# A two-layer interaction network on one core: six edits to the order of an already pipelined loop

## The chip, the cores and the metric

The kernel runs on one core of a Trainium2 chip. A core has a matrix engine (TensorE; in the profile PE for its matmuls and PEld for its weight loads), VectorE (DVE), ScalarE (ACT), GpSimd (POOL), and SyncE (SP), which here issues all transfers. Each engine works through its own list of instructions in order; semaphores make one wait for another. The metric is the device time in microseconds (us) of one execution.

## The reference

```python
# inputs (512, 40, 32); two layers, K = 32, F0 = 40, 200 outputs each
res = inputs
for wq, wk, wv, cw in params:
    x0_wk = inputs * wk
    x0_wv = inputs * wv
    xi_wq = res * wq
    phi = einsum('bfk,bgk->bkfg', x0_wk, xi_wq)
    alpha = softmax(phi, axis=2)                   # over f, 40 values
    x = alpha * transpose(x0_wv, (0, 2, 1))[:, :, :, None]
    x = x.reshape(B, K, -1)                        # (f, g): 40*40, then 40*200
    out = einsum('bkc,cj->bjk', x, cw[0])
    outs.append(out); res = out
return concatenate(outs, axis=1).sum(axis=-1)      # sum over k
```

Layer 0 has 40 x 40 arguments for each pair (b, k), layer 1 has 40 x 200. Layer 1's output is summed over k, so the kernel sums its weighted softmax over k first and multiplies by cw1 once for each b, at the end.

## The kernel before, in words

A tile is four values of b, with their 32 k: 128 rows. There are 128 tiles. Layer 1's arguments of a tile have another layout: two halves (h = 0, 1), each with ten chunks of 128 x 400. A chunk is the product of a matrix with a's parts on diagonals (`a_diag`) and q's parts (`q_st`), all bfloat16; a and q are cut into bfloat16 parts so that the product comes out in float32, and both go through memory to change their layout.

What happens to tile t, engine by engine, with layer 0 three to five tiles ahead in the same lists:

- GpSimd (line 668 on): layer 0's small products (L630), its arguments (`args0`, L638 and L642, each 128 x 1600), its weighting by the reciprocal and by v (`weight0`, L660 and L662), layer 1's v matrix (`build_v`, L621), and the remainders of a (`a_rows`, L648 and L655), for two tiles at once, in tiles of even t.
- ScalarE (line 559 on): the exponential of each chunk (L508), the exponential of layer 0 (`exp0`, L513), copies of layer 0's transposes (L519) and its output (`out_copy`, L523), the sum over k of layer 0 (`ks_copy`, L529), the casts of q (L539 to L544) and of a (L550), and the copy of z (`z_copy`, L557).
- VectorE (line 774 on): the reciprocal of layer 1's sums and its cutting into three bfloat16 parts (L757 to L767), four normalisations of a quarter of the tile each (L772), q's product, maximum and three differences (`q_stage`, L743 to L752), layer 0's bound of the arguments (L715 to L723), the bounds of a (L708, L709, even t), layer 0's sum and reciprocal (L727, L733).
- TensorE (line 399 on): the argument chunks (L320), the sums over f (L336), the spread of the reciprocal's parts over the rows (L347, into `psB`, six matmuls for each quarter), the weighted sum over k (`ksum`, L362 and L367), layer 0's transposes (L381), its product with cw0 (L389, a pair of records for each 200 columns) and its sum over k (`l0_ksum`, L395).
- SyncE (line 242 on): in each tile 16 loads of a, two loads of q, the stores of z, of layer 0's output and of q's parts, and for odd t of a's parts.

Chunks go through three PSUM banks in turn. `ARG_BANK` says which bank a chunk takes, `ARG_BACK` how many chunks back its bank was last used; TensorE waits until that chunk's exponential is done (line 317 on). The sums of a half wait for all ten exponentials of it. In TensorE's list chunks stand between the other work: in h = 0 chunks 0, 1, `l0_ksum`, chunk 2, sums and ksum of the half before, chunks 3 to 5, transposes, spread of quarter 0, chunk 6, the last transposes (for which ScalarE must have copied the first ones out of the same banks), chunk 7, and products between the rest, with the spread of quarter 1 ahead of chunk 9; in h = 1 chunks 0 to 2, sums, ksum, spread of quarter 2, chunks 3 to 5, products and chunks in turn, and last the spread of quarter 3. A spread waits for all four steps of the reciprocal and for the normalisation before it, which reads the same bank.

Every engine writes tiles -6 to 3 and 122 to 129 out one by one, and runs tiles 4 to 121 as a loop of 59 passes, two tiles each (`tiles_of`, line 172). The order is written by hand; nothing plans it. After the loop the sums z are loaded back, transposed and multiplied by cw1.

## Time and profile before

| | |
|---|---|
| time, median of 3 runs | 2842.98 us (2840.89 to 2847.33) |
| time of the profiled execution | 2851.44 us |
| its span, from the first to the last instruction | 2849.5 us |
| mean granted clock of TensorE | 0.984 |
| TensorE matmuls / weight loads busy | 2702.4 (95%) / 2206.9 us (77%) |
| VectorE / ScalarE / GpSimd busy | 2107.5 (74%) / 1877.5 (66%) / 1899.0 us (67%) |

Times in the profile are microseconds from the span's start. A row of the timeline is one instruction, or several of one line that follow each other, with its start and how long it lasted; what stands in brackets is how long the engine stood idle ahead of it and what ended that. Matmuls overlap in the engine, so a matmul's row reaches beyond the start of the next.

### The profile page before, as it was taken

The page shows a single profiled execution, that of the slowest core. Times are in us where ns is not written, and L with a number is a line of the kernel's source. Part 1 is how long each engine was busy: PE and PEld are TensorE (multiplying, and loading weights), DVE is VectorE, ACT ScalarE, POOL GpSimd, SP SyncE. Part 2 cuts the span into 40 slices and gives each one's busy share as a digit, 9 for nine tenths or more (in the row PEclk, how much of TensorE's full clock was granted, in tenths as well). Part 3 has the DMA queues.
Part 4 walks back from the last instruction along what each step waited for, and adds up shares of the span by engine and source line. Part 5 has one row for each costly group of instructions (what it writes and reads, how often), then busy time and mean ns, then how long its engine had stood idle before and what let it go on. Part 6 is the DMA issues. An engine that isn't in the chain of part 4 may idle for free.

```text
span 2849.5 us, 103040 instructions
## 1 busy us (share of the span) xinstructions
PE 2702.4 (95%) x34688; PEld 2206.9 (77%) x34688; DVE 2107.5 (74%) x2697; ACT 1877.5 (66%) x4353; POOL 1899.0 (67%) x1353
## 2 busy tenths in 40 slices
PE   3899999999999999999999999999999999999679
PEld 3678787878777878787787778787878787887479
DVE  4678887888777878787878778787878787876500
ACT  2677777776767676767676767676777777775322
POOL 6777777777777777777777776767676767673000
PEclk8999999999999999999999999999999999999889
DMA  5222222222222222222222222222222222223494
GB/s 155 67 57 54 54 54 55 54 54 53 56 53 54 53 55 54 57 50 57 52 59 48 60 49 60 48 61 48 61 47 61 48 61 47 60 54 85 89 168 86
DMA packets 418487, 177.96 MB, mean 62 GB/s; under 512 B 338771, under 2 KB 417683, under 8 KB 417811
## 3 DMA queue, kind: packets, MB, share of 16 engines
q1 hardware_dynamic: 418442, 177.34, 27.5%
q8 instruction: 31, 0.51, 0.1%
q14 instruction: 14, 0.11, 0.0%
HBM read 96.39 MB, written 80.77 MB: 62 GB/s over the span
## 4 chain that ended last, share of the span: by engine, by line
PE 80%; ACT 8%; issue 6%; SPq 2%; DMA 2%; DVE 1%; POOL 1%; ACTq 0%; DVEq 0%; POOLq 0%
PE psM L389 18%; PE psS L336 16%; PE psA L320 14%; PE psZ L362 12%; PE psB L347 8%; ACT E L508 5%; ACT y0T L519 3%; PE psZ L482 3%; PE psM L381 3%; PE psZ L367 3%; PE psM L395 2%; PE psM L492 1%; DMA cw_sb<-cw 1%; SPq L270 1%; SPq L213 1%
## 5 line engine op out<-in xcount | busy, mean ns | idle before, releaser
L508 ACT ACTIVATE E<-psA 128x400 f32<-128x400 f32 x2560 | 1174.2, 507 | 527.0 <-PE psA L320 513.0
L772 DVE TENSOR_TENSOR E<-E,psB 128x2000 f32<-128x2000 f32 x512 | 1138.3, 2223 | 360.9 <-PE psB L347 360.9
L320 PE MATMUL psA<-q_st,a_diag 128*128 128x200 bf16 x5120 | 746.7, 252 | 24.0 <-ACT E L508 13.6
L389 PE MATMUL psM<-cw_sb,y0T 124*128 124x200 f32 (+1 forms) x3328 | 732.9, 341 | 0.0
L660 POOL TENSOR_TENSOR arg<-arg,rec 128x1600 f32<-128x1600 f32 x128 | 368.5, 2879 | 452.3 <-DVE rec L733 452.3
L320 PEld LDWEIGHTS psA<-q_st,a_diag 128*128 128x128 bf16 x5120 | 510.2, 119 | 158.2 <-ACT E L508 65.4
L389 PEld LDWEIGHTS psM<-cw_sb,y0T 124*128 124x128 f32 (+1 forms) x3328 | 534.5, 192 | 0.3 <-ACT y0T L519 0.2
L336 PE MATMUL psS<-E,ones_f 128*32 128x200 f32 x10240 | 491.1, 337 | 0.1
L662 POOL TENSOR_TENSOR arg<-arg,s 128x1600 f32<-128x1600 f32 x128 | 467.4, 3651 | 10.0
L336 PEld LDWEIGHTS psS<-E,ones_f 128*32 128x32 f32 x10240 | 306.6, 110 | 122.2 <-issue 0.6
L362 PE MATMUL psZ<-E,v_st 128*32 128x200 f32 x8192 | 396.1, 334 | 5.0 <-DVE E L772 5.0
L642 POOL TENSOR_TENSOR arg<-arg,m 128x1600 f32<-128x1600 f32 x128 | 368.7, 2881 | 21.4 <-POOL arg L638 20.2
L347 PE MATMUL psB<-r_part,bck 128*128 128x200 bf16 x3072 | 352.2, 251 | 26.9 <-DVE E L772 11.1
L638 POOL TENSOR_TENSOR arg<-s 128x1600 f32<-128x1600 f32 x128 | 369.6, 2888 | 0.1
L347 PEld LDWEIGHTS psB<-r_part,bck 128*128 128x128 bf16 x3072 | 245.6, 98 | 128.7 <-issue 94.5
L362 PEld LDWEIGHTS psZ<-E,v_st 128*32 128x32 f32 x8192 | 266.2, 110 | 88.4 <-DVE E L772 6.6
L381 PE MATMUL psM<-ident,arg 128*124 128x128 f32 (+1 forms) x1664 | 257.1, 282 | 63.8 <-DMA cw_sb<-cw 31.3
L727 DVE TENSOR_REDUCE sum<-arg 128x40 f32<-128x1600 f32 x128 | 232.9, 1820 | 85.7 <-ACT arg L513 85.7
L519 ACT COPY y0T<-psM 124x512 f32<-124x512 f32 (+1 forms) x512 | 248.7, 521 | 64.5 <-PE psM L381 64.4
L621 POOL TENSOR_TENSOR v_st<-big,wv_mask 128x256 f32<-128x256 f32 (+1 forms) x512 | 220.9, 464 | 59.3 <-PE psZ L367 59.3
L381 PEld LDWEIGHTS psM<-ident,arg 128*124 128x124 f32 (+1 forms) x1664 | 186.8, 141 | 94.1 <-ACT y0T L519 39.0
L757 DVE RECIPROCAL psS<-psS 128x200 f32<-128x200 f32 x128 | 181.3, 1417 | 59.7 <-PE psS L336 59.7
(47 smaller groups left out, 1971.9 us busy)
## 6 DMA issues: line engine op xcount, KB each, us to landing
q_st<-q_parts SPq DMA_DIRECT2D x256, 200.0 KB, 3.6
a_diag<-a_parts SPq DMA_DIRECT2D x2048, 3.8 KB
q_parts<-q_out SPq DMA_DIRECT2D x128, 250.0 KB, 2.0
E<-z_dram SPq DMA_DIRECT2D x16, 1000.0 KB, 12.3
q_parts<-q_out SPq DMA_DIRECT2D x128, 100.0 KB, 2.0
z_dram<-zS SPq DMA_DIRECT2D x512, 25.0 KB, 1.6
z_dram<-zS SPq DMA_DIRECT2D x512, 12.5 KB, 1.4
q_parts<-q_out SPq DMA_DIRECT2D x128, 50.0 KB, 1.8
```

Of the source, the lines that this page charges most:

```text
L320: mm = nc.tensor.matmul(psA[:, bank, j * G:(j + 1) * G], a_diag[:, s, u, :, fa], q_st[:, s, u, :], start=True, stop=True)
L336: mm = nc.tensor.matmul(psS[32 * ul:32 * ul + 32, 0:G], ones_f[:, h], E[:, e, fa, ul * G:(ul + 1) * G], start=h == 0 and fa == 0, stop=h = ...
L347: mm = nc.tensor.matmul(psB[:, j * G:(j + 1) * G], bck[:, h, 2 * p + j, :], r_part[:, n, :], start=n == 0, stop=n == 2)
L362: nc.tensor.matmul(psZ[32 * fa:32 * fa + 32, a * G:(a + 1) * G], v_st[:, s, unit(h, ul), fa, :], E[:, e, fa, ul * G:(ul + 1) * G], start=h ...
L381: mm = nc.tensor.transpose(psM[0:n, bank, (c - lo) * P:(c - lo + 1) * P], arg0[:, s_of[0], c * CH0:c * CH0 + n], ident[:])
L389: mm = nc.tensor.matmul(psM[:, 0, 0:J], y0T[0:n, c, :], cw0_sb[0:n, c, :], start=i == 0, stop=i == NCH0 - 1)
L508: nc.scalar.activation(E[:, e, c // 2, (c % 2) * 2 * G:(c % 2 + 1) * 2 * G], psA[:, ARG_BANK[c], 0:2 * G], ACT.Exp).then_inc(exp_done, 1)
L638: nc.gpsimd.tensor_tensor(a3, s0[:, s, 0].unsqueeze(2).to_broadcast((P, F, F)), s0[:, s, 1].unsqueeze(1).to_broadcast((P, F, F)), ALU.mult ...
L642: nc.gpsimd.tensor_tensor(a3, a3, m0[:].unsqueeze(2).to_broadcast((P, F, F)), ALU.subtract).then_inc(arg0_done, 1)
L660: nc.gpsimd.tensor_tensor(a3, a3, rec0[:].unsqueeze(2).to_broadcast((P, F, F)), ALU.mult).then_inc(norm0_done, 1)
L662: nc.gpsimd.tensor_tensor(a3, a3, s0[:, s, 2].unsqueeze(1).to_broadcast((P, F, F)), ALU.mult).then_inc(y0_done, 1)
L772: v.tensor_tensor(x, x, psB[:, 0:2 * G].unsqueeze(1).to_broadcast((P, FA, 2 * G)), ALU.mult).then_inc(norm_done, 1)
```

## The change

1. **TensorE's loop turned.** A new `turned_tiles_of` cuts a tile's list ahead of chunk 7 of h = 1. A pass of the loop is now: the end of tile t, the main part of tile t + 1, its end, the main part of tile t + 2.
2. **Spread by parts.** The loop over the reciprocal's three parts is the outer one, and the wait for the reciprocal's steps is split: one step for the first part, three for the second, four for the third, in the first spread of a tile only. The spread of quarter 3 moves from behind chunk 9 to ahead of chunk 8, behind product 9 to 11. Chunk 7 of h = 0 moves between the third and the fourth group of transposes.
3. **Argument banks.** `ARG_BANK` and `ARG_BACK` change.
4. **z copied by VectorE**, behind the reciprocal's parts, instead of by ScalarE behind chunk 7 of h = 0.
5. **q differences on GpSimd**: the three subtractions move from VectorE to GpSimd (`q_diff`), one behind `build_v`, two ahead of `weight0`, with a semaphore of their own. In tiles of even t the second remainder of a moves behind `weight0`, the third to the next tile.
6. **Layer 0's exponential first**: `exp0` moves ahead of chunks 0 to 2 of h = 1. The casts of a follow the new order of the remainders.

```diff
-ARG_BANK = [0, 1, 2, 0, 1, 2, 0, 1, 2, 1]
-ARG_BACK = [4, 2, 4, 3, 3, 3, 3, 3, 3, 2]
+ARG_BANK = [0, 1, 2, 1, 0, 2, 1, 0, 1, 2]
+ARG_BACK = [3, 3, 3, 2, 4, 3, 3, 3, 2, 4]
+        def turned_tiles_of(engine, body, between):
+            body(FIRST, FIRST % 2, 0)
+            for t in range(FIRST, LOOP0):
+                body(t, t % 2, 1)
+                between(t)
+                body(t + 1, (t + 1) % 2, 0)
+            with engine.Fori(LOOP0 // 2, LOOP1 // 2) as pair:
+                for s in range(2):
+                    body(pair * 2 + s, s, 1)
+                    body(pair * 2 + s + 1, 1 - s, 0)
...
 @@ TensorE: spread
-                pe.wait_ge(part_step, 4 * (t + 1))
-                for j in range(2):
-                    for n in range(3):
+                for n in range(3):
+                    if h == 0 and p == 0:
+                        pe.wait_ge(part_step, 4 * t + (1, 3, 4)[n])
+                    for j in range(2):
                         mm = nc.tensor.matmul(psB[:, j * G:(j + 1) * G], bck[:, h, 2 * p + j, :], r_part[:, n, :],
-                                              start=n == 0, stop=n == 2)
+                                              start=n == 0 and j == 0, stop=n == 2, skip_group_check=True)
...
 @@ TensorE: the end of a tile
+                    def last_chunks():
+                        chunks(7)
+                        if live(T):
+                            l0_product(T, 9, 11)
+                        if live(t - 1):
+                            spread(t - 1, 1, 1)
+                        chunks(8)
+                        if live(T):
+                            l0_product(T, 11, NCH0)
+                        chunks(9)
+                    if h == end == 1:
+                        last_chunks()
+                    if end:
+                        continue
...
                             l0_transpose(T, 2)
+                        chunks(7)
+                        if live(T):
                             l0_transpose(T, 3)
-                        chunks(7)
...
 @@ ScalarE: body
+                    if h == 1 and live(t + 4):
+                        exp0(t + 4, s)
                     chunks(0, 1, 2)
...
                         chunks(7)
-                        if live(t - 2):
-                            z_copy(t - 2, s)
                         if s == 1 and live(t + 3):
-                            a_casts(t + 3, 2)
+                            a_casts(t + 3, 1)
                         chunks(8, 9)
...
-                        if live(t + 4):
-                            exp0(t + 4, s)
                         if s == 0 and live(t + 4):
                             a_casts(t + 4, 0)
-                        chunks(3, 4, 5, 6, 7)
-                        if s == 0 and live(t + 4):
-                            a_casts(t + 4, 1)
-                        chunks(8)
+                        if s == 1 and live(t + 3):
+                            a_casts(t + 3, 2)
+                        chunks(3, 4, 5, 6, 7, 8)
...
 @@ GpSimd: body
                     build_v(t, s)
-                if s == 0 and live(t + 4):
-                    a_rows(t + 4, 1)
+                if live(t + 2):
+                    q_diff(t + 2, s, 0)
+                if s == 1 and live(t + 3):
+                    a_rows(t + 3, 2)
+                if live(t + 2):
+                    q_diff(t + 2, s, 1)
                 if live(t + 4):
                     weight0(t + 4, s)
                 if s == 0 and live(t + 4):
-                    a_rows(t + 4, 2)
+                    a_rows(t + 4, 1)
...
+            def q_diff(T, s, step):
+                q, m, r = (qf[:, n, :] for n in range(3))
+                if step == 0:
+                    pool.wait_ge(q_casts, Q_CASTS * T + 1)
+                    nc.gpsimd.tensor_tensor(r, q, q_out[:, s, 2, :], ALU.subtract).then_inc(q_diffs, 1)
+                else:
+                    pool.wait_ge(q_casts, Q_CASTS * T + 4)
+                    nc.gpsimd.tensor_tensor(q_out[:, s, 1, :], m, q_out[:, s, 0, :], ALU.subtract).then_inc(q_diffs, 1)
+                    nc.gpsimd.tensor_tensor(q_out[:, s, 4, :], r, q_out[:, s, 3, :], ALU.subtract).then_inc(q_diffs, 1)
...
 @@ VectorE: body
                     reciprocal(t - 1)
+                if live(t - 2):
+                    z_copy(t - 2, s)
+                if r:
                     normalise(t - 1, 0, 0, 2 * (1 - s))
                     normalise(t - 1, 0, 1, 2 * (1 - s))
                 if live(t + 2):
-                    q_stage(t + 2, s, 1)
+                    q_max(t + 2)
...
-                if live(t + 2):
-                    q_stage(t + 2, s, 2)
```

## Rows read from the trace of the kernel before

**Rows 1.** The page: busy us (share of the span) x instructions, by engine.
```profile
PE 2702.4 (95%) x34688; PEld 2206.9 (77%) x34688; DVE 2107.5 (74%) x2697; ACT 1877.5 (66%) x4353; POOL 1899.0 (67%) x1353
```

**Rows 2.** Waits: engine, line, whom it waited for; us in total, times, longest.
```profile
POOL arg L660 <- DVE rec L733: 452.3, 128, 12.0
...
PEld psB L347 <- issue: 94.5, 256, 2.8
...
PEld psA L320 <- ACT E L508: 65.4, 202, 0.7
```

**Rows 3.** Timeline, an odd tile's end and the jump: start, duration, engine, line.
```profile
1416.86 0.86 PE L389 MATMUL psM<-cw_sb,y0T 124*128 124x200 f32 x4
...
1417.76 0.33 ACT L523 COPY o<-psM 128x200 f32<-128x200 f32 x1 [0.20 <-PE psM L389]
1417.85 0.46 PEld L347 LDWEIGHTS psB<-r_part,bck 128*128 128x128 bf16 x6 [0.17 <-DVE E L772]
...
1418.69 0.54 PE L320 MATMUL psA<-q_st,a_diag 128*128 128x200 bf16 x4 [0.15 <-ACT E L508]
```

**Rows 4.** Timeline, an even tile's end, where nothing jumps.
```profile
1438.30 0.69 PE L347 MATMUL psB<-r_part,bck 128*128 128x200 bf16 x6
...
1438.82 0.54 PE L320 MATMUL psA<-q_st,a_diag 128*128 128x200 bf16 x4
```

**Rows 5.** The loop's line: ns min/median/max, first and last start us.
```profile
L178 PEldq COMPARE_BRANCH  x59: 76/208/251, 199.8 to 2555.0; - x59
```

**Rows 6.** Timeline, the transposes of an odd tile.
```profile
1403.32 1.04 PE L381 MATMUL psM<-ident,arg 128*124 128x128 f32 x8
...
1403.95 0.37 DVE L767 TENSOR_TENSOR r_part<-psS,r_part 128x200 bf16<-128x200 f32 x1
...
1404.34 1.10 ACT L519 COPY y0T<-psM 124x512 f32<-124x512 f32 x2
1404.44 0.46 PEld L347 LDWEIGHTS psB<-r_part,bck 128*128 128x128 bf16 x6 [0.33 <-issue]
...
1405.17 2.24 DVE L772 TENSOR_TENSOR E<-E,psB 128x2000 f32<-128x2000 f32 x1 [0.85 <-PE psB L347]
...
1405.49 0.42 PEld L381 LDWEIGHTS psM<-ident,arg 128*124 128x124 f32 x4 [0.29 <-ACT y0T L519]
...
1405.75 0.26 ACT L519 COPY y0T<-psM 112x128 f32<-112x128 f32 x1
...
1406.07 0.64 PEld L389 LDWEIGHTS psM<-cw_sb,y0T 124*128 124x128 f32 x4
```

**Rows 7.** Timeline, the middle of that tile, between its two halves.
```profile
1408.62 1.91 ACT L508 ACTIVATE E<-psA 128x400 f32<-128x400 f32 x4 [0.50 <-PE psA L320]
...
1409.17 0.33 PEld L320 LDWEIGHTS psA<-q_st,a_diag 128*128 128x128 bf16 x4 [0.27 <-ACT E L508]
```

**Rows 8.** Timeline, the second half of an even tile.
```profile
1428.94 1.73 POOL L621 TENSOR_TENSOR v_st<-big,wv_mask 128x256 f32<-128x256 f32 x4
...
1431.06 0.42 DVE L747 SCALAR_TENSOR_TENSOR qf<-qf,amn 128x200 f32<-128x200 f32 x1
...
1431.67 0.19 DVE L715 TENSOR_REDUCE s0m<-s 128x1 f32<-128x40 f32 x1
...
1432.82 0.36 DVE L751 TENSOR_TENSOR q_out<-qf,q_out 128x200 bf16<-128x200 f32 x1
...
1433.88 1.82 DVE L727 TENSOR_REDUCE sum<-arg 128x40 f32<-128x1600 f32 x1 [0.43 <-ACT arg L513]
...
1436.06 2.18 DVE L772 TENSOR_TENSOR E<-E,psB 128x2000 f32<-128x2000 f32 x1
...
1436.42 0.87 PE L389 MATMUL psM<-cw_sb,y0T 124*128 124x200 f32 x4
```

**Rows 9.** Timeline near the program's start, of VectorE and of GpSimd.
```profile
43.02 3.71 DVE L747 SCALAR_TENSOR_TENSOR qf<-qf,amn 128x200 f32<-128x200 f32 x1
...
42.62 3.88 POOL L662 TENSOR_TENSOR arg<-arg,s 128x1600 f32<-128x1600 f32 x1
```

More of the change, by code:

```diff
@@ L170, in cin_kernel @@
         block = ctx.enter_context(nc.Block())
+        def turned_tiles_of(engine, body, between):
[8 more added lines that the diff above has]
+                    body(pair * 2 + s + 1, 1 - s, 0)
+            for t in range(LOOP1, END):
+                body(t, t % 2, 1)
+                between(t)
+                if t + 1 < END:
+                    body(t + 1, (t + 1) % 2, 0)
         def tiles_of(engine, body, between=None):
@@ L397, in _, with body @@
             s_of = [0]
-            def body(t, s):
+            def body(t, s, end):
                 T = t + 3
@@ L454, in body @@
                             l0_product(T, 7, 9)
-                        chunks(7)
-                        if live(T):
-                            l0_product(T, 9, 11)
-                        chunks(8)
-                        if live(T):
-                            l0_product(T, 11, NCH0)
-                        chunks(9)
-                        if live(t - 1):
-                            spread(t - 1, 1, 1)
             def between(t):
@@ L733, in recip0, with q_product, q_max @@
                 v.reciprocal(rec0[:], sum0[:]).then_inc(recip0_done, 1)
-            def q_stage(T, s, step):
-                q, m, r = (qf[:, n, :] for n in range(3))
-                at, casts = Q_STEPS * T, Q_CASTS * T
-                if step == 0:
-                    dve.wait_ge(misc_used, MISC * T + 5)
-                    if pos(T):
-                        dve.wait_ge(q_casts, casts)
-                    v.tensor_tensor(q, psM[:, 0, 0:J], w(4, G), ALU.mult).then_inc(q_steps, 1)
-                elif step == 1:
-                    dve.wait_ge(q_casts, casts + 2)
-                    dve.wait_ge(a_max, 2 * (T // 2 + 1))
-                    v.scalar_tensor_tensor(out=m, in0=q, scalar=amn[:, bass.ds(T, 1)], in1=m, op0=ALU.mult, op1=ALU.max).then_inc(q_steps, 1)
-                    v.tensor_tensor(r, q, q_out[:, s, 2, :], ALU.subtract).then_inc(q_steps, 1)
-                else:
-                    dve.wait_ge(q_casts, casts + 4)
-                    v.tensor_tensor(q_out[:, s, 1, :], m, q_out[:, s, 0, :], ALU.subtract).then_inc(q_steps, 1)
-                    v.tensor_tensor(q_out[:, s, 4, :], r, q_out[:, s, 3, :], ALU.subtract).then_inc(q_steps, 1)
+            def q_product(T):
+                if pos(T):
+                    dve.wait_ge(q_casts, Q_CASTS * T)
+                    dve.wait_ge(q_diffs, Q_DIFFS * T)
+                dve.wait_ge(misc_used, MISC * T + 5)
+                v.tensor_tensor(qf[:, 0, :], psM[:, 0, 0:J], w(4, G), ALU.mult).then_inc(q_steps, 1)
+            def q_max(T):
+                q, m = qf[:, 0, :], qf[:, 1, :]
+                dve.wait_ge(q_casts, Q_CASTS * T + 2)
+                dve.wait_ge(a_max, 2 * (T // 2 + 1))
+                v.scalar_tensor_tensor(out=m, in0=q, scalar=amn[:, bass.ds(T, 1)], in1=m, op0=ALU.mult, op1=ALU.max).then_inc(q_steps, 1)
             def reciprocal(t):
```

26 lines of the change are left out of this document (14 added, 12 removed).

## The prediction

> **What bounds the kernel now.** I first read the busy shares: TensorE's matmuls cover 2702.4 of 2849.5 us, the other three compute engines at most 74% each [rows 1]. So a tile lasts as long as TensorE's own list of work, plus whatever it stands still. A busy share hides short standstills, because a matmul's row is longer than the distance to the next one. So next I read the waits and looked only at those of TensorE's matmuls and weight loads (PEld): 94.5 us ahead of the spread's loads (L347), put down to "issue", and 65.4 us of argument loads (L320) on ScalarE's exponentials [rows 2]. GpSimd, by contrast, waits 452.3 us for VectorE's reciprocal: it has about 3.5 us to spare in each of the 128 tiles [rows 2]. Last I read the timeline of one pair of tiles in the loop. The reader should subtract starts there, not add durations: six bf16 matmuls of 200 columns run 0.52 us start to start [rows 4], and any longer distance is a stall. The standing still is in five places, each a few tenths of a microsecond, and each comes again in every tile or pair. These are what the change touches.
>
> **The change part by part.** Place by place, for the tile (128 of them) or the pair (59 loop passes).
>
> 1. TensorE's loop turned. At the end of an even tile the spread starts at 1438.30 and the next argument chunk at 1438.82: 0.52 us [rows 4]. At the end of an odd one, where the loop jumps, 1417.85 to 1418.69: 0.84 us [rows 3]. So the jump costs 0.32 us a pair. The jump itself takes 208 ns on TensorE's sequencer [rows 5]; behind it come the loop's counter and the three waits of a new tile, and ahead of it only the spread, whose loads had just been held up by a wait [rows 3], so little work was queued. After the change the jump stands behind four f32 products (0.70 us start to start), which wait for nothing, and ahead of one argument chunk with one wait. I take 0.30 of the 0.32: 59 x 0.30 = 17.7 us. Bounds: nothing, to 18.9.
>
> 2. Spread by parts, and a chunk put between the last two transposes. Eight transposes start at 1403.32 and last 0.88 as loads do, so the spread could start at 1404.20; it starts at 1404.45, behind the last part of the reciprocal (1403.95 + 0.37) [rows 6]. By parts it starts on time, since only its last third needs the last part, at 1404.54. But that gains hardly anything, as ScalarE decides what follows: its copies of the transposes end at 1404.34 + 1.10 = 1405.44, the last transposes' load follows at 1405.49, the third copy ends at 1405.75 + 0.26 = 1406.01, and the product's load stands at 1406.07, its matmul at 1406.15 [rows 6]. ScalarE's chain begins with exponentials that this change doesn't move. The product now comes right behind the transposes and can start at some 1406.09: 0.06 us a tile, 128 x 0.06 = 8 us. Bounds: nothing, to 0.57 a tile if both stalls (0.28 and 0.29) went, 73 us.
>
> 3. Argument banks in another order. At the half of the tile chunk 1 needs the bank that chunk 9, two chunks back, has just filled; the exponential of 9 ends at 1408.62 + 0.50 = 1409.12, and the loads stand still 0.27 until 1409.17; chunk 2 follows a chunk later, at 1409.38 [rows 7]. In the new order only chunk 2 needs chunk 9's bank. The exponential of 9 ends 0.06 earlier (place 2), and chunk 2 starts at 1409.12, with the 0.03 of a stopped queue 1409.15: 0.23 earlier, of which 0.17 is this place's: 128 x 0.17 = 21.8 us. Bounds: 0.10 to 0.27.
>
> 4. The spread ahead of chunks 8 and 9, and what frees VectorE for it. Now it waits 0.17 on the loads, 0.12 in matmul starts, for the third normalise [rows 3]. Moved, it is wanted behind the product that starts at 1436.42 in the even tile, so at 1437.12, minus the 0.23 gained by then: 1436.89 [rows 8]. VectorE must be done by then. The layer-0 exponential moves ahead of the second half's chunks and takes away the 0.43 us wait before the sum; the q differences leave VectorE. From the max of q at 1431.06 it is 0.61 to L715, the first difference's 0.28 of it by my estimate; the second difference stands at 1432.82, and there the sum comes up. So the sum starts at 1432.82 - 0.28 - 0.06 (place 2) = 1432.48 instead of 1433.88, and the normalise at 1434.66 instead of 1436.06; it ends at 1436.84 [rows 8]. The load can follow some 0.05 later, at 1436.89, its place in the list being 0.05 to 0.09 ahead of the matmul's: 0.04 us of stall in the even tile, none in the odd (the bounds of a (L708, L709) aren't taken there). Gain 0.08 and 0.12, mean 0.10: 12.8 us. Bounds: 0.12, to a loss of 0.5 (second rival).
>
> 5. What loses its cover. The copy of the layer-0 output (L523) starts 0.90 after the last product starts, 1417.76 against 1416.86, and takes 0.33 [rows 3]. The sum over k on TensorE needs it. Now a chunk, the spread and two chunks lie between; after the change three chunks, 0.53 behind the product's 0.70, so it is wanted at +1.23 and can start at +1.29 to +1.32. Cost 0.09; back comes 0.03, which the first chunks now wait for chunk 9's exponential. Net cost 0.06 a tile: 8 us. Bounds: nothing, to 0.3.
>
> 6. z copied by VectorE, a casts moved, differences on GpSimd: nothing. The copy (0.37 for 200 columns from PSUM, by L767, so some 0.58 for 400) lies in the 0.85 us in which VectorE waited for the spread, from 1404.32 to 1405.17 [rows 6]; the spread comes 0.25 earlier, which leaves 0.60. If z came late and the copy lay outside, the normalise and what follows it would be up to 0.58 a tile later. The three differences cost GpSimd 0.54 each, by 640 columns in 1.73 us [rows 8]; bounds 0.35 to 0.65. These 1.6 us lie ahead of its weighting, where it stood 3.5 us; the weighting's release, the reciprocal, comes 1.4 to 1.8 us earlier, and the next exponential finds its arguments in time. Queued behind GpSimd's wait for the casts are the weighting, and the next tile's arguments, for which TensorE and ScalarE wait; the casts come right behind the three exponentials of the half tile's first chunks, and end before the reciprocal by my count (some 1432.8 against 1434.7), so they hold up nothing. Writing q to memory comes about 1 us later in SyncE's queue, for a read half a tile on; no cost. The start and the end of the program stay, within 5 us.
>
> A row on two engines' ports: a max of q (L747, 0.42 in the loop) that started at 43.02 took 3.71 us and ended with GpSimd's L662 (42.62 + 3.88) [rows 9]. The Trainium skill ("SBUF — State Buffer", Who interferes with whom) says that a VectorE instruction with two SBUF inputs and a GpSimd instruction that reads SBUF shut each other out for a whole instruction. By that rule, the trace agrees: both operands of L747 lie in SBUF. It would make the differences on VectorE a risk that goes, and the new difference on GpSimd, just ahead of the max of q, one that comes; by the rule alone the second rival would hold, and the time be 2875 us.
>
> The sum: 17.7 + 8 + 21.8 + 12.8 - 8 = 52 us. The profiled execution lasted 2851.4 us (span 2849.5), so it would be 2799; the runs shown have a median of 2843.0, 0.3% lower, and so the prediction is 2791 us.
>
> **The rivals.**
> First, the turn brings nothing: the jump stalls wherever it is. For it, the two tile ends differ only in the jump [rows 3, 4]; against it, at the even tile's end the three waits of a new tile stand in the same place and cost nothing, so what the sequencer does can hide behind queued work. Time 2791 + 18 = 2809. Chance 10%.
> Second, slower: VectorE's max of q meets one of GpSimd's reads. GpSimd's build of v ends at 1430.67, 0.4 before the max [rows 8], and now a difference of 0.54 follows it. If GpSimd were as late as now, the max would start 0.2 to 0.6 later. It should not be late, since its weighting starts 1.4 to 1.8 earlier and the build with it, leaving about 0.6 us. What decides is that margin: if GpSimd's differences and its waits for casts eat it, the max waits for a difference (0.5, which brings the spread's stall to 0.4 and the total near 2840) or for a long instruction (2.2 to 3.7 [rows 9]). With a mean delay of 0.8 us in the chain the spread stands 0.7 a tile, 90 us against the 52: 2843 + 25 to 40, say 2875. It is slower from 0.6 us on. Chance 10%.
> Third, ScalarE is late at the tile's end: the output copy and chunk 9's exponential now stand close before the work that needs them. If TensorE's sum over k stands 0.3 instead of 0.06, 31 us are lost: 2822. Speaks for it that cover goes; against, that the rows give 0.09 for it. Chance 14%.
> Fourth, more than I count: the two transposes' stalls (0.57) go for the larger part, as ScalarE starts its half tile sooner. 2791 - 35 = 2756. Chance 10%.
> The forecast itself has 56%, with 2778 to 2804.
>
> **How the numbers follow.** The range 2764 to 2830 leaves out the far side of the second and of the fourth case. A difference under 0.2% (6 us) can't be told from none. Faster by more: the forecast, the first, third and fourth case but for a remainder, 86%; the same 4%, mostly where the second case is mild; slower 10%.
>
> **What would show it.** The distance from spread or product over the jump: loads of the first chunk behind it with under 0.05 us of idle (1). No "issue" ahead of the transposes' spread, but still some 0.2 to 0.4 on the transposes for ScalarE's copies (2). The waits of L320 for exponentials down from 65 to under 20 us (3). The spread's waits for L772 at 5 us or less, the max of q at 0.42 us throughout the loop (4, second rival). Loads of the sum over k waiting some 0.1 us for the output's copy (5). A pair of tiles at 39.8 us where it now takes 40.6, the distance of the jumps, (2555.0 - 199.8) / 58 [rows 5]. I am wrong if GpSimd's waits vanish, or if ScalarE releases most of TensorE's idle time.

## The result, and the profile after

| | before | after |
|---|---|---|
| median, us | 2842.74 | 2791.39 |
| range, us (4 runs each) | 2840.89 to 2847.33 | 2789.80 to 2794.02 |
| profiled execution, us | 2851.44 | 2790.84 |
| its span, us | 2849.5 | 2788.9 |
| granted TensorE clock, share of full | 0.984 | 0.988 |
| pair of tiles, jump to jump, us | 40.607 | 39.826 |

The ratio is 0.9818, with an interval of 0.9801 to 0.9835: 51 us faster. A pair of tiles takes 0.781 us less, which over the 59 passes is 46.1 us. The two profiled spans differ by 60.6, but the one of before lay 8.7 us above its median. Of the 14.5 us outside the loop, 3.9 come before the first sums (they start at 88.18 instead of 92.07), 7.8 after the last (163.7 us to the end instead of 171.5), and the rest, about 3, in the tiles that are written out.

The page's busy times, answering [rows 1] (engine, busy us, share of the span, instructions):

```profile
PE 2690.9 (96%) x34688; PEld 2210.7 (79%) x34688; DVE 2038.9 (73%) x2441; ACT 1777.9 (64%) x4225; POOL 2101.7 (75%) x1737
```

GpSimd was at 1899 us and has 1.58 us more a tile: three differences of 0.57, of which two overlap a little. TensorE's share hardly says anything; as before, it is its waits that show the change, answering [rows 2] (engine, what, line, releaser: us in total, times, longest):

```profile
POOL q_out L682 <- ACT q_out L572: 318.3, 128, 6.5
POOL arg L688 <- DVE rec L765: 106.4, 126, 3.4
PEld psM L400 <- ACT y0T L546: 50.3, 253, 0.7
PEld psB L366 <- issue: 41.8, 129, 0.7
PEld psB L366 <- DVE E L800: 12.4, 8, 2.6
PEld psA L338 <- ACT E L535: 7.8, 20, 0.6
```

The argument loads' wait for exponentials (L320 there, L338 here) fell from 65.4 us to 7.8. The spread's loads stood 94.5 us on "issue" and stand 41.8. Third from the top is what is left: 253 waits, two in nearly every tile, of the transposes' loads for ScalarE's copies. They have grown, from 39.0 us in 130 waits: with the spread on time, the chunk and the transposes behind it arrive at ScalarE earlier. GpSimd's 452.3 us ahead of its weighting became 106.4, and 318.3 at its new wait for the casts: it still has over 3 us a tile to spare.

The groups of the loop's jump and of the max of q (line, engine, operation, count: least, median and greatest ns, from and to in us), the first answering [rows 5]:

```profile
L180 PEldq COMPARE_BRANCH  x59: 83/215/246, 209.9 to 2519.8; - x59
L780 DVE SCALAR_TENSOR_TENSOR qf<-qf,amn x128: 419/421/3707, 41.0 to 2580.5; 128x200 f32<-128x200 f32 x128
```

And the timeline of one pair (start, duration, engine, line; the bracket is idle time before it and who ended it). The four stretches answer [rows 3], [rows 6], [rows 7] and [rows 8]:

```profile
1386.68 0.68 PE L366 MATMUL psB<-r_part,bck 128*128 128x200 bf16 x6
1387.20 0.34 PE L338 MATMUL psA<-q_st,a_diag 128*128 128x200 bf16 x2
1387.37 0.87 PE L408 MATMUL psM<-cw_sb,y0T 124*128 124x200 f32 x4
1388.07 0.68 PE L338 MATMUL psA<-q_st,a_diag 128*128 128x200 bf16 x6
1388.27 0.33 ACT L550 COPY o<-psM 128x200 f32<-128x200 f32 x1 [0.20 <-PE psM L408]
1388.65 0.61 PE L414 MATMUL psM<-o,ones_k 128*128 128x200 f32 x2
1389.10 0.34 PE L338 MATMUL psA<-q_st,a_diag 128*128 128x200 bf16 x2
...
1393.45 1.04 PE L400 MATMUL psM<-ident,arg 128*124 128x128 f32 x8
1394.32 0.68 PE L366 MATMUL psB<-r_part,bck 128*128 128x200 bf16 x6
1394.38 0.56 DVE L806 COPY zS<-psZ 128x400 f32<-128x400 f32 x1
1395.04 2.24 DVE L800 TENSOR_TENSOR E<-E,psB 128x2000 f32<-128x2000 f32 x1
1395.13 0.13 PEld L400 LDWEIGHTS psM<-ident,arg 128*112 128x112 f32 x1 [0.17 <-ACT y0T L546]
1395.62 0.41 PEld L400 LDWEIGHTS psM<-ident,arg 128*124 128x124 f32 x4 [0.21 <-ACT y0T L546]
1396.17 0.94 PE L408 MATMUL psM<-cw_sb,y0T 124*128 124x200 f32 x4
...
1398.88 0.76 PE L338 MATMUL psA<-q_st,a_diag 128*128 128x200 bf16 x6
1399.57 1.91 PE L354 MATMUL psS<-E,ones_f 128*32 128x200 f32 x40
...
1404.35 2.18 DVE L800 TENSOR_TENSOR E<-E,psB 128x2000 f32<-128x2000 f32 x1
1405.90 0.86 PE L408 MATMUL psM<-cw_sb,y0T 124*128 124x200 f32 x4
1406.60 0.68 PE L366 MATMUL psB<-r_part,bck 128*128 128x200 bf16 x6
```

Subtract starts again. From 1386.68 to 1387.20 the spread takes 0.52: nothing is lost. The three chunks from 1388.07 take 0.58 to the sum over k, though six such matmuls run in 0.52, because the sum waits for the copy at L550 (1388.27 + 0.33). The sum itself takes 0.45, where two of its kind need 0.36. In the half tile's stretch the z copy ends at 1394.94, 0.10 before VectorE's next normalise, which waits for the spread: it is free. Two loads of transposes wait for ScalarE. At the last stretch the normalise ends at 1406.53, and the spread starts 0.70 after the product, as soon as it could.

The same subtraction, as means over all passes:

| place | before | after | gain a pair | forecast |
|---|---|---|---|---|
| 1, work ahead of the jump to work behind it | 0.86 | 0.52, no stall | 0.33 | 0.30 |
| 2, transposes' start to the product's end | 3.54 | 3.50 | 0.08 | 0.12 |
| 3, chunks 0 to 2 at the half tile | 0.864 | 0.693 | 0.34 | 0.34 |
| 4, chunk 9 and what follows, per tile | 0.291 | 0.175 | 0.23 | 0.20 |
| 5, three chunks and the sum over k, per tile | 0.88 unstalled | 1.02, less 0.03 given back | -0.21 | -0.12 |
| sum | | | 0.77 | 0.84 |

(Place 1 took 0.84 in most passes before and 0.88 in about a third of them, so its mean is above the 0.84 of the pass that was read.) These places give 0.77 of the 0.78. But a difference between two traces says where time went, not which edit took it.

### The profile page after: what moved, and what is told of

The parts are those of the page before. It is cut to its first block, busy times and chain, and to the rows that moved or that the text cites. A ratio compares the mean times of both kernels' runs of the same rounds, so it can differ in the third digit from the quotient of the medians.

```text
span 2788.9 us, 103493 instructions
## 1 busy us (share of the span) xinstructions
PE 2690.9 (96%) x34688; PEld 2210.7 (79%) x34688; DVE 2038.9 (73%) x2441; ACT 1777.9 (64%) x4225; POOL 2101.7 (75%) x1737
## 4 chain that ended last, share of the span: by engine, by line
PE 94%; DMA 2%; SPq 1%; DVE 1%; POOL 1%; issue 1%; ACT 0%; POOLq 0%; DVEq 0%
PE psM L408 21%; PE psS L354 17%; PE psA L338 16%; PE psZ L381 12%; PE psB L366 10%; PE psM L400 8%; PE psZ L509 3%; PE psZ L386 3%; PE psM L414 2%; PE psM L519 1%; DMA cw_sb<-cw 1%; SPq L231 1%; SPq L288 1%; DMA arg<-z_dram 1%; DVE E L800 0%
## 5 line engine op out<-in xcount | busy, mean ns | idle before, releaser
L408 PE MATMUL psM<-cw_sb,y0T 124*128 124x200 f32 (+1 forms) x3328 | 742.1, 343 | 0.0
L338 PE MATMUL psA<-q_st,a_diag 128*128 128x200 bf16 x5120 | 708.3, 251 | 7.2 <-DMA q_st<-q_parts 4.0
L338 PEld LDWEIGHTS psA<-q_st,a_diag 128*128 128x128 bf16 x5120 | 495.0, 119 | 110.9 <-issue 40.7
L688 POOL TENSOR_TENSOR arg<-arg,rec 128x1600 f32<-128x1600 f32 x128 | 368.6, 2879 | 106.4 <-DVE rec L765 106.4
L366 PEld LDWEIGHTS psB<-r_part,bck 128*128 128x128 bf16 x3072 | 260.5, 98 | 80.7 <-issue 41.8
L682 POOL TENSOR_TENSOR q_out<-qf,q_out 128x200 bf16<-128x200 f32 x128 | 73.1, 571 | 318.3 <-ACT q_out L572 318.3
L400 PE MATMUL psM<-ident,arg 128*124 128x128 f32 (+1 forms) x1664 | 263.0, 285 | 48.8 <-DMA cw_sb<-cw 29.3
L546 ACT COPY y0T<-psM 124x512 f32<-124x512 f32 (+1 forms) x512 | 254.6, 532 | 65.1 <-PE psM L400 65.0
L400 PEld LDWEIGHTS psM<-ident,arg 128*124 128x124 f32 (+1 forms) x1664 | 186.7, 141 | 99.1 <-ACT y0T L546 50.3
```

The lines of the kernel that those rows point to most:

```text
L338: mm = nc.tensor.matmul(psA[:, bank, j * G:(j + 1) * G], a_diag[:, s, u, :, fa], q_st[:, s, u, :], start=True, stop=True)
L366: mm = nc.tensor.matmul(psB[:, j * G:(j + 1) * G], bck[:, h, 2 * p + j, :], r_part[:, n, :], start=n == 0 and j == 0, stop=n == 2, skip_gr ...
L400: mm = nc.tensor.transpose(psM[0:n, bank, (c - lo) * P:(c - lo + 1) * P], arg0[:, s_of[0], c * CH0:c * CH0 + n], ident[:])
L408: mm = nc.tensor.matmul(psM[:, 0, 0:J], y0T[0:n, c, :], cw0_sb[0:n, c, :], start=i == 0, stop=i == NCH0 - 1)
L688: nc.gpsimd.tensor_tensor(a3, a3, rec0[:].unsqueeze(2).to_broadcast((P, F, F)), ALU.mult).then_inc(norm0_done, 1)
```

## The experiments

All differences below are between medians; the pair's distance times 64 pairs gives each of them within 6 us, but for the z copy's. Beside these runs the kernel before had a median of 2846.5 to 2848.3 us, against 2842.7 in the first comparison. So a ratio, taken against its own comparison, shows each kernel 3 to 6 us faster than its median beside 2842.7 would.

| kernel | median, us | ratio to before (interval) | pair, us |
|---|---|---|---|
| after | 2791.39 | 0.9818 (0.9801 to 0.9835) | 39.826 |
| after, loop not turned | 2791.94 | 0.9808 (0.9792 to 0.9825) | 39.823 |
| before, loop turned | 2827.73 | 0.9930 (0.9917 to 0.9942) | 40.281 |
| after, old banks | 2881.32 | 1.0115 (1.0098 to 1.0132) | 41.239 |
| before, new banks | 2844.63 | 0.9991 (0.9982 to 1.0000) | 40.546 |
| after, one wait for the spread | 2793.07 | 0.9813 (0.9796 to 0.9829) | 39.820 |
| after, spread last | 2775.47 | 0.9741 (0.9725 to 0.9757) | 39.552 |
| after, layer-0 exponential late | 2938.57 | 1.0321 (1.0305 to 1.0338) | 42.113 |
| after, differences on VectorE | 2890.34 | 1.0154 (1.0139 to 1.0170) | 41.459 |
| after, z copy on ScalarE | 2798.80 | 0.9834 (0.9819 to 0.9849) | 39.834 |
| after, one more GpSimd read | 2934.09 | 1.0307 (1.0291 to 1.0323) | 42.108 |
| after, ScalarE's copies first | 2745.08 | 0.9646 (0.9631 to 0.9661) | 39.033 |
| after, spread last and copies first | 2726.52 | 0.9577 (0.9563 to 0.9591) | 38.763 |

**Is it the turn? Undone in the kernel after, and done alone in the kernel before.**

```diff
-            turned_tiles_of(pe, body, between)
+            tiles_of(pe, lambda t, s: (body(t, s, 0), body(t, s, 1)), between)
```

> The changed kernel with TensorE's loop unturned: a pass of the loop begins with a tile's chunk 0 again, all else as changed. If the turn is worth what the sum gave it (place 1), the time is 2791 + 18 = 2809 us or more: the jump now stands behind one argument chunk of 0.17 us instead of a spread of 0.52, so up to 0.35 a pair more, less the 0.14 that the first chunks and the sum over k now stand anyway; 2809 to 2820. Rival (the first of the prediction: the jump stalls wherever it is): 2791, within 4.

> The kernel before with TensorE's loop turned and nothing else. The changed kernel unturned took 2792, as the changed one did: with all else changed the turn was worth nothing. New theory: the 0.32 us a pair were not the jump's alone; the sequencer can't run ahead through a load that still waits, and the spread's load, held up by VectorE, stood just ahead of the jump. Turned, the old kernel has its jump behind products that wait for nothing: 59 x 0.32 = 19 us less, a ratio of 0.993. Rival (the stall at the tile's end has another cause than the jump, such as the three waits of a new tile, and the turn does nothing in either kernel): ratio 1.000.

In the kernel before, the turn alone brings 20.5 us: place 1, as counted (59 passes of 0.33 are 19.6). In the kernel after it brings nothing: with the jump back at the end of the odd tile the pair takes 39.823. The timelines say why. First the kernel before with the loop turned, around the odd tile's end:

```profile
1386.35 0.69 PE L364 MATMUL psB<-r_part,bck 128*128 128x200 bf16 x6
1386.87 0.55 PE L337 MATMUL psA<-q_st,a_diag 128*128 128x200 bf16 x4
```

The stall is gone, though this spread still comes 0.28 after its chunk and not 0.17, held by the normalise: 0.52 from spread to chunk. Now the last jump of the kernel after with the loop not turned, by its group of jumps:

```profile
L196 PEldq COMPARE_BRANCH  x59: 83/215/251, 191.6 to 2501.3; - x59
```

and by its timeline, the last pass's end:

```profile
2501.42 0.68 PE L366 MATMUL psB<-r_part,bck 128*128 128x200 bf16 x6
2502.11 0.87 PE L408 MATMUL psM<-cw_sb,y0T 124*128 124x200 f32 x4
2502.81 0.68 PE L338 MATMUL psA<-q_st,a_diag 128*128 128x200 bf16 x6
```

The sequencer decides the jump at 2501.3, while the last work ahead of it, chunk 9, starts at 2502.81: it is 1.5 us ahead of the matmuls, and 0.2 us of jump vanish in that. (This last jump leaves the loop; in a pass that goes on, the jump comes at 1386.28 and chunk 9 at 1387.73, just as far apart.) In the kernel before, the load just ahead of the jump was the spread's, held back by its wait for the normalise [rows 3], and the jump came within 0.1 us of it. There the last pass tells more. Its jump, at 2555.0, isn't taken:

```profile
2554.86 0.69 PE L347 MATMUL psB<-r_part,bck 128*128 128x200 bf16 x6
2555.39 0.55 PE L320 MATMUL psA<-q_st,a_diag 128*128 128x200 bf16 x4
```

The spread was held there too, and the same waits of a new tile follow, yet the chunk comes after 0.53. The jump that isn't taken lasts 0.076 us, the others 0.207 or more. So the stall belongs to the taken jump and not to the waits. And in these kernels it costs time only where the load just ahead of it is held. Two things remove that, each sufficient: the turn puts the jump elsewhere; the other edits, which bring the spread forward and on time, leave chunk 9's unheld loads there. The 0.33 a pass is won once. My first rival, that the turn brings nothing, was right of the edit in this kernel, but not for its reason (a jump that stalls wherever it is) and not with its 2809: the stall didn't stay.

**The banks, undone in the kernel after, and done alone in the kernel before.**

```diff
-ARG_BANK = [0, 1, 2, 1, 0, 2, 1, 0, 1, 2]
-ARG_BACK = [3, 3, 3, 2, 4, 3, 3, 3, 2, 4]
+ARG_BANK = [0, 1, 2, 0, 1, 2, 0, 1, 2, 1]
+ARG_BACK = [4, 2, 4, 3, 3, 3, 3, 3, 3, 2]
```

> The changed kernel with the old order of the argument banks. By itself the bank order was put at 0.17 us a tile at the tile's middle, which would give 2791 + 22 = 2813. But chunk 9 no longer has a spread behind it at the tile's end, and with the old order chunk 1 of the next tile waits there too, for an exponential that comes behind the copy of layer 0's output: it ends 1.63 after the last product starts, chunk 1 would be due at 1.05. That adds some 0.5 a tile, of which 0.1 is there already: 2791 + 128 x (0.17 + 0.45) = 2870. Theory (the bank order and the moved spread need each other): 2855 to 2880. Rival (the terms just add): 2813.

> The kernel before with the new order of the argument banks and nothing else. Theory (in the old list of TensorE the spread still stands behind chunk 9, so only the wait at the tile's middle goes): 0.17 to 0.20 a tile, 22 to 26 us, a ratio of 0.991 to 0.992. Rival (the bank order is worth what its undoing in the changed kernel cost, 90 us): 0.968.

Undone, they cost 90 us, 0.70 a tile, which is the upper end of what I expected and 1 us over. The argument loads' wait for exponentials is back, twice as large as before the change. It stands in two places, the tile's end and its middle:

```profile
PEld psA L338 <- ACT E L535: 126.2, 263, 0.9
```

```profile
1394.60 0.16 PEld L338 LDWEIGHTS psA<-q_st,a_diag 128*128 128x128 bf16 x2 [0.69 <-ACT E L535]
1405.35 0.33 PEld L338 LDWEIGHTS psA<-q_st,a_diag 128*128 128x128 bf16 x4 [0.27 <-ACT E L535]
```

The distance between the spreads of quarters 1 and 3, with the tile's middle between them, grows by 0.17 in the mean, which is place 3. The distance from quarter 3 to the next quarter 0 grows by 0.53: with the old banks, chunk 1 of the next tile waits for chunk 9's exponential, and the spread that used to stand between the two is now ahead of chunk 8. So about 22 of the 90 us are the term of the prediction. About 68 are a stall that the old banks bring at the spread's new place; in the kernel before, where the spread covers it, 0.03 a tile stood there. No run has the old banks with the spread last.

Done alone they bring 1.9 us, and I had expected 0.8 to 0.9%. The half tile's stall goes there too (0.864 to 0.693), but from chunk 9 to the spread the distance grows from 0.291 to 0.458, by the same 0.17. Waits and timeline of the kernel before with new banks:

```profile
PEld psB L347 <- DVE E L772: 39.4, 118, 0.3
```

```profile
1405.79 0.68 PE L347 MATMUL psB<-r_part,bck 128*128 128x200 bf16 x6
1411.48 1.82 DVE L727 TENSOR_REDUCE sum<-arg 128x40 f32<-128x1600 f32 x1 [0.80 <-ACT arg L513]
1415.88 0.46 PEld L347 LDWEIGHTS psB<-r_part,bck 128*128 128x128 bf16 x6 [0.33 <-DVE E L772]
```

TensorE arrives earlier at the spread, and VectorE does not: its sum still waits 0.80 for the late layer-0 exponential. So the gain at the half tile is given back at the next meeting with VectorE: place 3's 21.8 us need a shorter list of VectorE's. The turn's gain, alone, is not eaten in the same way, and the spreads' distances say why. From quarter 1 to quarter 3 it is 10.11 us in the kernel before, 10.11 with new banks and 10.11 with the loop turned: between them stands a chain of normalise, max of q, casts, layer-0 exponential, sum and normalise, which the spread of quarter 1 (1405.79) starts and for which that of quarter 3 waits. Place 3 lies inside this stretch, where TensorE isn't the last to arrive. The jump lies outside it, and from quarter 3 to the next quarter 0 the turn brings 6.92 down to 6.76 in the mean of the tiles.

**VectorE's list, undone one by one.** The layer-0 exponential back behind the casts of q; and the three differences back on VectorE, at their old places.

```diff
-                    if h == 1 and live(t + 4):
-                        exp0(t + 4, s)
                     chunks(0, 1, 2)
...
                             q_cast(t + 2, s, 1)
+                        if live(t + 4):
+                            exp0(t + 4, s)
```

```diff
+            def q_diff(T, s, step):
+                q, m, r = (qf[:, n, :] for n in range(3))
+                if step == 0:
+                    v.tensor_tensor(r, q, q_out[:, s, 2, :], ALU.subtract).then_inc(q_diffs, 1)
+                else:
+                    dve.wait_ge(q_casts, Q_CASTS * T + 4)
+                    v.tensor_tensor(q_out[:, s, 1, :], m, q_out[:, s, 0, :], ALU.subtract).then_inc(q_diffs, 1)
+                    v.tensor_tensor(q_out[:, s, 4, :], r, q_out[:, s, 3, :], ALU.subtract).then_inc(q_diffs, 1)
```

> The changed kernel with layer 0's exponential back behind the casts of q. It then ends some 3 us later, VectorE's sum starts 1.3 (even tile) to 1.6 (odd) later and with it the third normalise, for which the moved spread has 0 to 0.3 to spare. Theory (the exponential's place pays for the spread's new place): 1.35 a tile, 2791 + 173 = 2964, within 25: slower than before the change. Rival (the two edits only remove the 0.12 stall of place 4): 2791 + 15 = 2806.

> The changed kernel with the three differences of q back on VectorE, the first behind the max of q, two ahead of layer 0's sum, where they wait for ScalarE's casts. The sum starts 0.84 (even) to 1.15 (odd) later, by rows of the changed kernel, and with it the normalise for which the moved spread waits. Theory (the differences had to leave, since the chain to the third normalise has nothing to spare): 0.87 a tile, 2791 + 111 = 2902, within 30. Rival (VectorE is busy for 73%, so 1.1 us a tile find room): 2791, within 10.

They cost 147 and 99 us: more than the whole change brings, each. Waits of the kernel with the late exponential:

```profile
DVE sum L759 <- ACT arg L540: 172.1, 127, 8.7
PEld psB L366 <- DVE E L800: 169.6, 131, 2.6
```

and of the one with VectorE's differences:

```profile
PEld psB L366 <- DVE E L805: 128.4, 131, 2.6
```

The spread's loads, which wait 12.4 us for the normalise after the change, wait 170 and 128: what VectorE's list comes later than it had to spare arrives in full at TensorE. The first cost 1.14 us a tile where I expected 1.35: measured from the spread of quarter 1, the sum starts 1.14 later in even tiles and 1.55 in odd ones, and in the odd ones VectorE had 0.41 to spare.

These prices hold for the spread's new place. The distance from the spread of quarter 1 to that of quarter 3 is 8.77 us in the changed kernel, and 9.83 in the kernel, further down, whose only difference is that the spread of quarter 3 is back behind chunk 9. There the third normalise ends 1.12 (even tiles) and 1.53 us (odd) ahead of that spread. By these rows I estimate that the late exponential would cost some 0.07 a tile there, 10 us, and the differences (0.89 and 1.16 later) nothing. No run shows it.

**The z copy, back on ScalarE behind chunk 7.**

```diff
                         chunks(7)
+                        if live(t - 2):
+                            z_copy(t - 2, s)
...
                     reciprocal(t - 1)
-                if live(t - 2):
-                    z_copy(t - 2, s)
-                if r:
```

> The changed kernel with the copy of z back on ScalarE, behind chunk 7. Theory (both engines have room there: ScalarE stood 0.86 ahead of chunk 9's exponential, VectorE's copy lay in its wait for the spread): 2791, within 5. Rival (the copy delays the exponentials of chunks 8 and 9 by its 0.5 us, for which chunk 2 of the next half waits): 2791 + 64 = 2855.

In the loop it makes no difference, 39.834 against 39.826. The 7 us that it is slower lie outside: the last sums are 4 us late and the stretch behind them takes 4 more. It was more than expected, and I have no cause: that last stretch varied between 161.7 and 172 us among all kernels here.

**The second rival's mechanism, made to happen.** GpSimd reads a further 896 columns from SBUF and writes a product that nobody uses, started by TensorE's third chunk of the second half tile, just ahead of the max of q.

```diff
+                if live(t):
+                    if pos(t):
+                        pool.wait_ge(scratch_done, t)
+                    pool.wait_ge(arg_done, CHUNKS * (2 * t + 1) + 3)
+                    nc.gpsimd.tensor_tensor(scratch[:], ident[:].unsqueeze(1).to_broadcast((P, 7, P)),
+                                            ones_k[:].unsqueeze(1).to_broadcast((P, 7, P)), ALU.mult).then_inc(scratch_done, 1)
```

> The changed kernel with one more GpSimd instruction in each tile, a product of two constants of 128 x 896 from SBUF (some 1.7 us) into a scratch tile, released by chunk 2 of the second half, so that it runs across VectorE's max of q. Nothing depends on it, and GpSimd has more idle time ahead of the casts than it takes. Theory (the prediction's second rival as a mechanism: both read two SBUF operands, so the max waits for GpSimd's instruction): the max of q 0.6 to 1.3 us later, the spread's stall 0.6 (even) to 1.0 (odd) a tile: 2791 + 100 = 2893, within 30, and rows of L747's successor of 0.9 us and more. Rival (only GpSimd's own time counts): 2791, max of q at 0.42.

Its timeline, its group of maxima of q, and its waits:

```profile
1412.91 2.13 POOL L709 TENSOR_TENSOR scratch<-ident,ones_k 128x896 f32<-128x896 f32 x1
1413.36 1.91 DVE L788 SCALAR_TENSOR_TENSOR qf<-qf,amn 128x200 f32<-128x200 f32 x1
```

```profile
L788 DVE SCALAR_TENSOR_TENSOR qf<-qf,amn x128: 472/1695/3709, 43.2 to 2722.2; 128x200 f32<-128x200 f32 x128
```

```profile
PEld psB L368 <- DVE E L808: 166.9, 129, 2.7
```

An instruction of 0.42 us takes 1.70 at the median. The one shown lasts from 1413.36 to 1415.27, until 0.23 us after GpSimd's read is over at 1415.04. So the lock of [rows 9] is real in the loop too. The Trainium skill ("SBUF — State Buffer", Who interferes with whom) says this of a VectorE instruction with two SBUF inputs beside a GpSimd one that reads; this trace agrees. The price was 143 us where I expected 100, and the read 2.13 us instead of 1.7. In the change as made it doesn't arise: the group above has the max of q at 0.421 at the median, and no longer than 0.425 anywhere in the loop; the 3.71 is from the program's start, beside a weighting of layer 0, as in [rows 9]. GpSimd's first difference ends 1.1 us ahead of the max of q in the pair shown (at 1399.59, the max starting at 1400.70).

**The spread's parts.** One wait for all of the reciprocal, as before, in place of three.

```diff
+                if h == 0 and p == 0:
+                    pe.wait_ge(part_step, 4 * (t + 1))
                 for n in range(3):
-                    if h == 0 and p == 0:
-                        pe.wait_ge(part_step, 4 * t + (1, 3, 4)[n])
```

> The changed kernel with one wait for all four steps of the reciprocal ahead of the first spread, the order of its six matmuls as changed. The spread starts 0.28 us later in each tile. Theory (ScalarE's copies decide what follows, place 2): the last transposes start when they do now, so 2791 + 0 to 5. Rival (the stall removed there was a gain of its own): 2791 + 128 x 0.28 = 2827.

The parts are worth 1.7 us by the medians and nothing by the pair's distance (39.820 against 39.826). Its waits:

```profile
PEld psB L366 <- DVE r_part L795: 32.7, 119, 1.1
PEld psM L400 <- ACT y0T L546: 24.7, 129, 0.7
```

The spread now waits 32.7 us for the reciprocal, and the transposes behind it 25.6 us less for ScalarE's copies. One wait takes the other's place: ScalarE decides here, as place 2 said.

**What the move of the spread costs.** Only the spread of quarter 3 goes back behind chunk 9.

```diff
-                        if live(t - 1):
-                            spread(t - 1, 1, 1)
                         chunks(8)
...
                         chunks(9)
+                        if live(t - 1):
+                            spread(t - 1, 1, 1)
```

> The changed kernel with the spread of quarter 3 back behind chunk 9. Theory (places 4 and 5: the move took away the cover of layer 0's output copy and of chunk 9's exponential, and VectorE, now relieved, is done in time for either place): the 0.06 in the first chunks and the 0.08 ahead of the sum over k go, nothing comes: 2791 - 128 x 0.13 = 2774. Rival (the move itself is the gain of place 4): the wait of 0.12 a tile for VectorE comes back, 2791 + 15 = 2806.

It is 16 us faster than the change. From that kernel's timeline, normalise, spread, chunks, sum over k:

```profile
1397.74 2.18 DVE L800 TENSOR_TENSOR E<-E,psB 128x2000 f32<-128x2000 f32 x1
1401.05 0.68 PE L366 MATMUL psB<-r_part,bck 128*128 128x200 bf16 x6
1401.56 0.51 PE L338 MATMUL psA<-q_st,a_diag 128*128 128x200 bf16 x4
1401.90 0.53 PE L414 MATMUL psM<-o,ones_k 128*128 128x200 f32 x2
```

With the spread over the output copy again, the chunks take 0.34 and the sum over k 0.36: place 5's cost is gone, and the spread, with VectorE's list shortened, waits for nothing there either: the normalise ends at 1399.92. So place 4's stall was cured by VectorE's shorter list alone. Of what the change moved, this spread costs: an earlier place helps nothing against a late normalise, it only wants it sooner. By the distances above it is also what made the undoing of the banks, the exponential and the differences so dear.

**ScalarE's copies ahead of its exponentials, alone and with the spread last.** The order becomes exponentials 3, 4, copies 0, 1, exponential 5, copy 2, exponential 6, copy 3, exponential 7.

```diff
-                        chunks(3, 4, 5)
+                        chunks(3, 4)
                         if live(T):
...
                             chunk_copy(T, 1)
-                        chunks(6)
+                        chunks(5)
                         if live(T):
                             chunk_copy(T, 2)
+                        chunks(6)
+                        if live(T):
                             chunk_copy(T, 3)
```

> The changed kernel with ScalarE's copies of layer 0's transposes ahead of exponentials 5 and 6, the spread of quarter 3 where the change put it. Theory (the waits for these copies, 0.35 a tile, are what is left of place 2, and the two edits of the run that took 2727 add): 2727 + 16 = 2743, within 6. Rival (the third normalise is late for the moved spread once the half before is shorter): 2755 to 2770.

> The changed kernel with the spread of quarter 3 behind chunk 9 (as in the run that took 2775) and ScalarE's copies of layer 0's transposes ahead: exponentials 3 and 4, copies 0 and 1, exponential 5, copy 2, exponential 6, copy 3. Theory (ScalarE's order sets the last transposes and the product, place 2): the waits of 0.13 and 0.16 on the transposes and 0.08 ahead of the product go, 0.35 a tile: 2775 - 45 = 2730, within 10. Rival (VectorE's normalise is then late for the second spread, which has some 0.1 to spare): 2775 - 0.1 x 128 = 2762.

Alone 46 us, together with the last edit 65 us less than after the change: 2726.5 us, 4.2% under the kernel before, and the fastest measured. The two add. The page of the kernel with both:

```profile
PE 2625.4 (96%) x34688; PEld 2221.9 (82%) x34688; DVE 2039.3 (75%) x2441; ACT 1786.8 (66%) x4225; POOL 2104.1 (77%) x1737
```

and its transposes and product, from its timeline:

```profile
1397.97 0.60 PE L400 MATMUL psM<-ident,arg 128*124 128x128 f32 x4
1398.46 0.94 PE L408 MATMUL psM<-cw_sb,y0T 124*128 124x200 f32 x4
```

The two waits a tile for ScalarE's copies, 50.3 us after the change, are down to 2.9 in all, and the product stands 0.49 behind its last transposes. TensorE's share is 96% again, with 65 us less of both: the reading "95% busy, nothing left" of the kernel before would have been wrong.

## Why the prediction came out, and where it did not

The time (2791 forecast, 2791.4 measured), the likeliest case and the pair (39.8, 39.826) came out. The steps, in their order:

1. **The turn** (17.7 us): the size was about right, 0.33 a pair where I took 0.30, and its cause, an emptied queue behind a held load. The attribution failed. I looked at what the jump would be moved to, not at whether place 4 would clear the load ahead of where it was; it does, and the turn on top is worth nothing. It was counted once, so the sum didn't suffer.
2. **Parts and transposes** (8 us): 0.04 a tile instead of 0.06. That ScalarE decides was right, and that the parts as such bring nearly nothing. The upper bound of 0.57 was the one worth chasing: ordering ScalarE's work brought 46 us.
3. **Banks** (21.8 us): 0.17 a tile in the trace, exactly. Missed: that this can be cashed only if VectorE's chain becomes shorter as well, for alone it brought 1.9 us; and that the spread's new place needs the new banks, for taken away from the change they cost 90, of which 0.53 a tile stand at the tile's end, for which my sum has no term.
4. **VectorE freed** (12.8 us): 0.117 a tile where I took 0.10. I allowed 0.04 of stall in the even tile, and there is none: the normalise ended 0.07 before the spread's matmul. But I priced it together with the spread's move, and the move had no part in the gain: with the spread back behind chunk 9 it doesn't wait either.
5. **Lost cover** (8 us): mis-sized. The sum over k starts 0.06 late and then takes 0.08 longer, 0.11 a tile net of the 0.03 given back, where I took 0.06, so 14 us; the removal gave 16. The wait came as counted: the copy starts at +0.90 (1388.27 against 1387.37) and the sum at +1.28, where I had +1.29 to +1.32. What I hadn't counted is the 0.08 behind it. A load that was held starts with its matmul (both at 1388.65), and not ahead of it under the matmul before, so its time shows.
6. **Moved to idle engines**: nothing, as forecast, for the copy in the loop (0.56 in a gap, 0.10 left) and GpSimd's 1.58 us a tile. The start and the end moved by 3.9 and 7.8 us in the profiled executions, and not within 5; the end's share is as unexplained as its scatter.

Terms 1 to 6 summed to 0.84 a pair against 0.77 found at their places; the start, the end and the written-out tiles brought some more than I allowed, and the total met the forecast partly for that reason, which is luck. And the sum was right of the whole list only: of its terms taken as edits, the turn was worth nothing, the banks alone 2 us, and the spread's move cost 16.

Of the rivals: the first is told above. The second's mechanism exists and costs 143 us when it strikes, but GpSimd kept its distance. The third, ScalarE late at the tile's end, happened at about a third of its size, 0.11 a tile instead of 0.3. The fourth, that the transposes' stalls go, did not happen with this change and did with another order.

## What to carry to other kernels

Stalls read off a trace add up as places, but not as edits: two edits may each remove the same stall, and a stall removed on one engine comes back at the next meeting point if the engine it meets there wasn't ahead of it. So before an edit is priced, ask of the whole list who arrives last at each meeting point after all edits, and undo each edit once in the final kernel: a part of one of these six cost 16 us. What an edit costs when undone is not its share of the gain either: by the estimate above nearly all of the late exponential's 147 us are a price that another edit, the spread's new place, had put on it. Where a busy engine still waits for an idle one, as TensorE at 96% for ScalarE at 64%, reorder the idle one's list first.

## What the runs showed of the hardware

- The jump of TensorE's sequencer takes 0.208 to 0.215 us at the median when it is taken, and 0.076 to 0.083 when the loop is left. It costs the matmuls nothing while the sequencer is ahead of them (1.5 us at the loop's end here); just behind a load held by a wait the taken jump cost 0.33 us a pass, and the one not taken nothing.
- The first load of the sum over k starts 0.08 us ahead of its matmul when nothing holds it (1401.82 against 1401.90 in the kernel with the spread last). Held by a wait, it starts together with its matmul, and the two matmuls took 0.45 us instead of 0.36.
- A VectorE instruction of 0.42 us became one of 1.70 at the median, and of up to 3.71, behind GpSimd reads of 2.13 to 3.88 us, and ended only after them.
- GpSimd took 0.57 us for a difference of 128x200 f32 (2.9 ns a column) and 2.13 us for a product of 128x896 with broadcast inputs (2.4 ns a column), and 2.88 to 3.64 us for products and differences of 128x1600, with one input broadcast or both (1.8 to 2.3 ns). Short instructions cost more a column here, so a price by the column, read from a long one, was a lower bound.
